# State-space scan: sums of four jobs cut into four parts, one behind each job's input products, and a new order of clearing at group borders

**Profiler page.** One profiled execution on the slowest core, in us unless ns is written; L12 is line 12 of the kernel. 1 busy time (PEld: TensorE's weight loads), 2 busy tenths in 40 slices (PEclk: granted clock), 3 DMA queues, 4 the chain that ended last, 5 costly groups with the idle time before them and its releaser, 6 DMA issues. The chain is left out here.

```text
span 7604.4 us, 176982 instructions
## 1 busy us (share of the span) xinstructions
PE 6251.3 (82%) x72100; PEld 4454.1 (59%) x72100; DVE 5819.9 (77%) x10537; ACT 3453.3 (45%) x7490; POOL 3122.1 (41%) x1651
## 2 busy tenths in 40 slices
PE   6455555699978779989998899988778789999999
PEld 5454555477767644444444444444455478888888
DVE  8899999455547779889998889889455476777775
ACT  4333333233323377777777777776344311111111
POOL 0000000111100069999998899989121122222222
PEclk8766777799998899999999999999799899999999
DMA  3211111111012231111211111120111200000000
GB/s 97 63 39 42 46 45 37 56 40 40 30 31 95 107 87 38 36 44 34 52 39 44 35 39 42 32 55 10 60 49 40 77 11 7 7 7 8 7 7 6
DMA packets 385825, 312.46 MB, mean 41 GB/s; under 512 B 169443, under 2 KB 354790, under 8 KB 384646
## 3 DMA queue, kind: packets, MB, share of 16 engines
q1 hardware_dynamic: 382566, 300.75, 13.7%
q10 hardware_dynamic: 2464, 0.26, 0.0%
HBM read 193.93 MB, written 106.95 MB: 40 GB/s over the span
## 5 line engine op out<-in xcount | busy, mean ns | idle before, releaser
L1858 POOL TENSOR_TENSOR ss_ch<-ss_h,ss_c_all 128x1024 f32<-128x1024 f32 x1024 | 2411.7, 2385 | 303.6 <-DVE ss_h L1881 295.0
L1881 DVE TENSOR_TENSOR_SCAN ss_h<-ss_decay,banks 128x1024 f32<-128x1024 f32 x1024 | 2295.2, 2276 | 288.1 <-PE banks L1784 262.5
L1784 PE MATMUL banks<-ss_diag,ss_dxT 128*32 128x256 f32 x32768 | 1971.0, 387 | 222.7 <-DVE ss_h L1881 145.4
L1784 PEld LDWEIGHTS banks<-ss_diag,ss_dxT 128*32 128x32 f32 x32768 | 1035.6, 111 | 1294.6 <-DVE ss_h L1881 444.0
L1837 ACT ACTIVATE ss_decay<-ss_dt,ss_neg_a 128x510 f32<-128x510 f32 x2048 | 1359.7, 711 | 441.0 <-DVE ss_h L1881 436.9
L627 PE MATMUL banks<-ms_rprod,ident 128*128 128x128 f32 x2048 | 466.6, 400 | 510.1 <-DVE ms_rprod L713 510.1
L1828 ACT ACTIVATE ss_diag<-ident,ss_bT 128x128 f32<-128x128 f32 x2048 | 695.0, 387 | 236.1 <-PE banks L1784 226.8
L2183 POOL TENSOR_TENSOR pk_blockhot<-pk_onehot,pk_parts 128x2048 bf16<-128x2048 bf16 x96 | 345.4, 3626 | 1103.1 <-DVE pk_parts L2421 1103.1
L627 PEld LDWEIGHTS banks<-ms_rprod,ident 128*128 128x128 f32 x2048 | 431.7, 264 | 539.9 <-DVE ms_rprod L713 476.0
L1047 DVE TENSOR_REDUCE l_nmax<-banks 128x2 f32<-128x512 f32 (+1 forms) x512 | 318.1, 621 | 347.0 <-PE banks L1032 345.3
L1791 PE MATMUL banks<-ss_ch,ss_stacked 128*32 128x512 f32 x4096 | 536.6, 595 | 4.0 <-POOL ss_ch L1858 4.0
(11 more groups left out here) (295 smaller groups left out, 9393.3 us busy)
## 6 DMA issues: line engine op xcount, KB each, us to landing
ss_c_all<-keep_cn SPq DMA_DIRECT2D x512, 64.0 KB, 2.1
ss_dt<-keep_dt SPq DMA_DIRECT2D x256, 128.0 KB, 3.7
keep_v<-ms_cx_values SPq DMA_DIRECT2D x32, 512.0 KB, 2.8
l_va<-keep_v SPq DMA_DIRECT2D x32, 512.0 KB, 5.4
l_kf<-keep_k SPq DMA_DIRECT2D x32, 256.0 KB, 2.9
keep_x<-l_x SPq DMA_DIRECT2D x32, 256.0 KB, 2.2
keep_xc<-si_xc SPq DMA_DIRECT2D x16, 512.0 KB, 3.4
keep_zs<-si_zs SPq DMA_DIRECT2D x16, 512.0 KB, 4.5
```

Of the source, the lines that this page charges most:

```text
L1784: m = T_.matmul(inp[u % 2][s * CB:(s + 1) * CB, g, :, t * P:(t + 1) * P], inputs[i % 2][0][:, g, t, u * CB:(u + 1) * CB], diag[slot][:, g, ...
L1858: G_.tensor_tensor(whole(ch[u % CHS]), whole(h[u % 4]), whole(c_all[slot]), ALU.mult).then_inc(weighed, 1)
L1881: V.tensor_tensor_scan(whole(h[u % 4]), whole(decay[u % 4]), whole(inp[u % 2]), 0.0, ALU.mult, ALU.add).then_inc(scanned, 1)
```

**Timings so far.**

| what | value |
|---|---|
| time, median of 3 | 7584.88 us (7574.54 to 7586.03) |
| the profiled execution, its own time | 7606.2 us |
| its span | 7604.4 us |
| TensorE / VectorE / ScalarE / GpSimd busy, whole span | 82% / 77% / 45% / 41% |
| mean granted TensorE clock | 0.908 |
| first scan to last gate of the scan stage | 2716.2 us to 5322.0 us |

**Reference program.**

```python
def _ssm_scan(xc, A_log, B_w, C_w, D_param, dt_w, dt_b):
    A = -jnp.exp(A_log)
    Bx = xc @ B_w.T
    Cx = xc @ C_w.T
    dt = jax.nn.softplus(xc @ dt_w.T + dt_b) + 0.0001
    def step(h, inp):
        dt_t, Bx_t, Cx_t, x_t = inp
        dA = jnp.exp(dt_t[..., None] * A)
        h = dA * h + (dt_t * x_t)[..., None] * Bx_t[:, None, :]
        y = jnp.einsum('bdn,bn->bd', h, Cx_t) + D_param * x_t
        return (h, y)
...
    y = _ssm_scan(xc, A_log, B_w, C_w, D_param, dt_w, dt_b)
    y = y * jax.nn.silu(z)
```

**Change tried.** A sum of four jobs is cut into four parts, one per sequence g and state n, each of four matmuls of 256 columns (one for each of the four jobs). One part stands behind the input matmuls of every job: parts 0 and 1 behind the third and fourth job of the next four, parts 2 and 3 behind the first and second job of the four after that. The clearing matmuls keep their shape and move to behind jobs 3, 7, 11 and 13 of a group's first block; the gates move to behind scans 0, 2, 5 and 9. After the last job the remaining two parts of the third sum and all four of the fourth follow.

```diff
--- before.py
+++ after.py
@@ -1727,6 +1727,7 @@
     c_loaded = [st.sem(f"c_loaded{n}") for n in range(2)]
     gates_loaded, ys_stored = st.sem("gates_loaded"), st.sem("ys_stored")
     LOADS = 2 * G * DMA
+    GATES = (0, 2, 5, 9)
 
     def fixed(k):
         return isinstance(k, int)
@@ -1785,37 +1786,43 @@
                                       diag[slot][:, g, t, s, :, :].rearrange("p n t -> p (n t)"), start=True, stop=True, skip_group_check=True)
             m.then_inc(entered, 1)
 
-        def add(v, n, of):
+        def add(v, cols, of, start):
 
             for w in range(FOUR):
-                m = T_.matmul(sums[v][w * CB:(w + 1) * CB, :], stacked[:, :], of(v * FOUR + w), start=n is None, stop=False, skip_group_check=True)
+                m = T_.matmul(sums[v][w * CB:(w + 1) * CB, cols], stacked[:, :], of(v * FOUR + w), start=start, stop=False, skip_group_check=True)
             return m
 
         def clear(i, v):
             after(T_, read_out, i * IB - IB + v + 1)
-            add(v, None, lambda u: zeros[:, :])
-
-        def total(i, k, v, n):
-            if n == 0:
+            add(v, slice(0, G * T), lambda u: zeros[:, :], True)
+
+        def total(i, k, v, part):
+
+            if part == 0:
                 T_.wait_ge(weighed, number(i, k, v * FOUR + FOUR))
-            m = add(v, n, lambda u: ch[u % CHS][:, :, n, :])
-            if n == NQ - 1:
+            g, n = part // NQ, part % NQ
+            m = add(v, slice(g * T, (g + 1) * T), lambda u: ch[u % CHS][:, g, n, :], False)
+            if part == G * NQ - 1:
                 m.then_inc(summed, 1)
 
         def step(i, k, u, slot):
             enter(i, k, u, slot)
             v, w = u // FOUR, u % FOUR
-            if fixed(k) and k == 0 and w == 1:
+            if fixed(k) and k == 0 and w == 3 and v < 3:
                 clear(i, v)
-            if w > 1:
-                if v:
-                    total(i, k, v - 1, w - 2)
-                elif block_back(i, k):
-                    total(*block_back(i, k), FOUR - 1, w - 2)
+            if fixed(k) and k == 0 and u == 13:
+                clear(i, 3)
+            part, v = ((w - 2, v - 1) if w > 1 else (w + 2, v - 2))
+            if v >= 0:
+                total(i, k, v, part)
+            elif block_back(i, k):
+                total(*block_back(i, k), v + FOUR, part)
 
         blocks_of(T_, step)
-        for n in range(NQ):
-            total(GROUPS - 1, BLOCKS - 1, FOUR - 1, n)
+        for part in (2, 3):
+            total(GROUPS - 1, BLOCKS - 1, FOUR - 2, part)
+        for part in range(G * NQ):
+            total(GROUPS - 1, BLOCKS - 1, FOUR - 1, part)
 
     def scalar(A):
         def lay(i, k, u, slot):
@@ -1879,8 +1886,8 @@
             V.wait_ge(decayed, m + 1)
             after(V, weighed, m - 3)
             V.tensor_tensor_scan(whole(h[u % 4]), whole(decay[u % 4]), whole(inp[u % 2]), 0.0, ALU.mult, ALU.add).then_inc(scanned, 1)
-            if i and fixed(k) and k == 0 and u % FOUR == 0:
-                gate(i - 1, u // FOUR)
+            if i and fixed(k) and k == 0 and u in GATES:
+                gate(i - 1, GATES.index(u))
 
         blocks_of(V, step)
         for v in range(FOUR):
```

**Outcome.** Change in run time: -1.8%.

The changed kernel takes 7444.05 us (median; 7440.85 to 7451.58) against 7585.45 us: a ratio of 0.9817, 95% interval 0.98 to 0.9834, 141 us less. The profiled execution has a span of 7439.0 us. From the first scan to the end of the last gate the scan stage went from 2605.8 us (2716.2 to 5322.0) to 2453.4 us (2705.0 to 5158.3), 152 us less in the two profiled executions. These two lie further apart than the medians: that of the kernel before took 7606.2 us, 21 us above its median, that of the changed kernel 7440.85 us, 165 us less.

A forecast was written before the change was run, and what follows sets the result against it. The prediction took GpSimd's products as the scan stage's nearest limit. Hidden late starts 60, borders 50 and steady pace 15 us sum to 125 us, 7585 - 125 = 7460 us, range 7415 to 7540 us.

The forecast's parts named there:

- The limit: Scan stage: GpSimd's 1024 products are its nearest limit, 2411.7 us busy, 2.355 us a job.
- TensorE's step: TensorE's job carrying a sum falls from 2.59 to 2.16 us, so no step exceeds a scan (2.276 us).
- The lead that hides late starts: At loop returns TensorE starts late; VectorE's lead over GpSimd hides 60 of 80 us at an estimated 32 places.
- The borders: Seven group borders cost 67 us; clearing then waits for no gate, which gives 50 us back.
- Steady jobs: Steady pace in the scan stage gives perhaps 15 us more.
- The way to slower: Product reusing the ch ring waits for a sum's later last part, one job in four: 128 us, 7713 us; slower 0.03.

**Why the prediction was right.**

The forecast was 7460 us (7415 to 7540); measured were 7444.05 us. Its direction and its main mechanism held, while two of its three terms were mis-sized in opposite directions. It gave 0.93 to faster, and the kernel is faster beyond its interval (ratio 0.9817, 0.98 to 0.9834). Against a bar of 2% this gain falls short, and so did the forecast itself (7460 of 7585 us, 0.9835).

The main cause of the 141 us: TensorE's work for a job was made even, 20 units of 256 columns in each instead of 16 in two jobs of four and 24 in the others, so that VectorE stays about two jobs ahead of GpSimd, the engine that sets the pace. In ordinary jobs a finished scan lay 0.2 to 0.5 us before its product began, and lies 2.2 to 2.6 us now (medians), about one product of 2.39 us more. With the even parts alone the kernel took 7481.38 us against 7591.41 us, 110 us less. The second cause is the new order of clears and gates at the group borders, 63 us less by itself (7528.35 us). The two overlap by 32 us, since both shorten the borders: GpSimd's gaps there fell by 49.0 us with the parts alone, by 64.1 us with the order alone and by 80.3 us with both.

**The limit: held.** GpSimd's products were said to be the nearest limit. After the change it is busy 60.00 of 60 us inside a group, and now TensorE waits for it:

```profile
PEld banks L1792 <- POOL ss_ch L1865: 163.2, 178, 6.1
...
POOL ss_ch L1865 <- PE banks L1792: 34.0, 25, 4.2
```

These are the waits of the sums' weight loads for products, and of products for sums (us, times, longest). One product takes 2.39 us (median). The Trainium skill, "GPSIMD Engine Reference", section 3.1, has about 2.6 cycles an element at 1.2 GHz for a two-input tensor_tensor; for 1024 elements that is an estimate of 2.2 us ahead of dispatch, and the measured 2.39 us lies 8% above it.

**TensorE's step: held.** 2.16 us were forecast for entry and part; two steps in the timeline of the changed kernel begin 2.17 us apart (3190.49 and 3192.66). That it is the evenness and not the smaller matmul was shown by leaving two parts each behind every third and fourth job: 7601.14 us against 7591.41 us, no gain.

**The lead that hides late starts: held as a mechanism, mis-sized as a term.** At a return of the hardware loop TensorE starts late, and queued products were to cover it: 32 such starts costing 80 us were assumed, 60 us of them hidden. There are 16 (two returns of the loop in each of 8 groups); the steps that failed were the count, never read off the trace, and the price, taken from one return of 2.57 us. They cost 66.8 us, as single returns went up to 8.3 us, and 39.9 us were hidden. That queued products hide them was shown by allowing VectorE two jobs less ahead, with TensorE's steps untouched: it brought the gaps at the returns back to 62.4 us and those at the borders from 15.0 to 42.0 us. That run lost the whole gain, but some 90 us of its loss are closer pacing in ordinary jobs. One job less ahead cost nothing (0.9816 against 0.9817 of the time before), and the likely reason is read from the trace and not tested: TensorE's wait for the four products of a sum holds the lead at about two jobs already.

TensorE stood about 3 us at a return, before (3.03 us at one, but 7.0 and 7.1 us at two) and after (3.30 us at one), and away from the returns and the first jobs no stop of it in the changed kernel's stage is over 1.15 us. The DMA records of both traces show what comes with the stop: at each of the 32 returns a packet of 16 KB of an instruction queue starts 0.06 to 0.34 us into it, and TensorE goes on 1.4 to 1.8 us after the packet has landed. At the return of 3879.70 to 3882.73 us, for one, the only DMA packet in the window of 3879 to 3883 us is such a packet, from 3879.83 to 3881.07 us. Packets of this kind come about every 6 to 7 us in ordinary jobs too, so it is their place in the stop, 32 times of 32, that speaks for a wait for instructions; no run changed it. The Trainium skill, "Runtime: NRT & Kernel Launch", section "Instruction fetch mechanics", says that a taken branch whose target is outside the fetched pages waits until that page is fetched, and the packets and stops at the returns agree with it.

**The borders: the mis-sized term on the other side.** 67 us were assumed for seven borders and 50 us of gain. GpSimd's gaps there were 95.3 us and fell to 15.0 us, 80 us. What stayed, 15.0 us, is near the 17 us that the forecast left for gates and clears; the step that failed was the cost, read too low, 67 instead of 95.3 us. It came from a window (3660 to 3720 us, 48.50 us busy) that began some 17 us ahead of the border and ended before its last gap of 2.3 us: shifted to 3672 to 3732 us, GpSimd is busy only 45.67 us. It was also taken less the group's mean pace, a mean that itself held the loop returns. The forecast named the wait for the gate, but not the clock, which was lower there: at a border TensorE waited 2.02 us for a gate, and the entry behind it took 3.45 instead of 1.91 us, in windows with a granted clock of 0.89 to 0.94, a mix of the levels 1.2 and 2.4 GHz. After the change the clock there is 1.00, and each of the two halves of the change reaches that alone.

**Steady jobs: held.** 15 us were forecast; GpSimd's gaps elsewhere fell from 16.5 to 1.7 us. Adding up, 60 + 50 + 15 = 125 us forecast, 39.9 + 80.3 + 14.8 = 135 us of gaps measured. These are of the two profiled executions, in which the stage became 152 us shorter: the other 17 us are about 7 us of gaps too short for the count and 10.6 us less busy time of the products (2401.1 against 2411.7 us), which follow each other more closely.

**The way to slower: its wait exists, at less than its price.** It held that products would wait for the last, later part of a sum in one job of four, 128 us in all. Such waits appeared, 34.0 us in 25 places, at the loop returns, once at each border and twice at the stage's start, not in ordinary jobs, where queued products keep GpSimd busy longer than the part is late. Closing that sum earlier, with two longer steps ahead of the return, took the time to 7474.02 us.

**What to carry to other kernels.**

When an engine off the limit alternates short and long steps, look at the longest step against the pace of the limit, not at the mean: the same work spread evenly let the engine in between build a lead of two jobs, and that lead paid for stalls elsewhere. Find out which wait caps a lead before deepening or trimming a ring; here the trace points to the consumer's wait for four products, not to the ring of buffers. Work that waits for another engine, like a clearing behind a gate, belongs a few steps behind what it waits for, and count such places in the trace instead of assuming them.

**What the runs showed of the hardware.**

The return of a hardware loop has no fixed price. It cost GpSimd between 2.4 and 8.3 us in one execution of the kernel before, and between 0.44 and 4.15 us in the changed kernel, where queued products cover part of it. The trace of the kernel before splits the spread. At eight of the 16 returns TensorE stopped once, for 2.9 to 3.2 us, and GpSimd lost 2.4 to 2.8 us. At six it lost 4.0 to 5.2 us: there TensorE stopped a second time, for 1.4 to 1.8 us, or the entry behind the stop ran at a granted clock of 0.56 to 0.66, or both. At two it stood 7.0 and 7.1 us, with two instruction packets of 16 KB one behind the other in the stop (4124.81 and 4129.19 us in one of them), and GpSimd lost 8.2 and 8.3 us. Nothing in the code differs between these returns, and why one gets the second stop or packet stays open.

A stall of nearly one length does not always lower the clock. After a stop of 3.30 us TensorE's weight loads came at half their rate (granted clock 0.88 over 3196 to 3210 us); after another of 3.26 us at the return before it, they did not (1.00 over 3124 to 3132 us). At the borders stops of 2.0 us with other waits between them were enough (0.89 to 0.94).
